# A ViT tower of two layers on one core: the class token's expert tile ahead of routing

## The chip, the cores and the metric

One core of one Trainium2 chip. The time is that of one launch on the device in microseconds, the median of several runs. The engines are TensorE (PE in the profile), VectorE (DVE), ScalarE (ACT), GpSimd (POOL) and SyncE (SP), which here only issues transfers. Each works through its own instructions in order and waits on semaphores.

## The reference

128 images of 3 x 84 x 84 give six tokens each of width 256: a class token in front (cls_tok, the same for all images), four tokens from four windows of nine patches, and a second class token from a cross attention over the four. Then two layers with residuals, each on a layer norm:

```python
h = tokeniser(x)                     # patch conv, kv product of 36 patches, local attention, (128, 5, 256)
h = concatenate([broadcast(cls_tok), h], axis=1)            # (128, 6, 256)
h = h + attention(ln(h))             # causal over the 6 tokens, 16 heads, linear bias
h = h + ternary_ffn(ln(h))
h = h + gated_linear_attention(ln(h))    # a state that runs over the tokens in order
h = h + experts(ln(h))
# experts: key = floor(x @ wr + br) mod 8; y = relu(x @ W1[key] + b1[key]) @ W2[key] + b2[key]
```

Both attentions look backwards only, so the first token's row depends on cls_tok alone and is equal in all 128 images; so is its expert.

## The kernel before

Partitions are images (P = 128); S = 6 is the number of tokens. A tile is the 128 x 256 values of one token.

**Tokeniser, about 10 to 250 us.** Each of the 36 patches goes through the steps CP (GpSimd copies it out of a strip of the image), XT (TensorE transposes it), CA and CB (the patch convolution, ten matmuls of 256 columns), BS, RS, XH (layer norm on VectorE and GpSimd), HT (transpose) and KV (product with la_wkv, four matmuls of 512 columns). For each window W0 to W7 and L0 to L4 do the local attention and its products. X0, X1, X2 make the last token from the four windows.

**Layers.** Step S1 to S11 of a token are the two attentions and the ternary part: S1 transposes h, S2 makes q, k, v, A1 to A3 the causal attention on VectorE, S3 and S4 its projection, S5 and S6 the ternary product, S7 and S8 the products of the second layer, G1 to G3 its attention (G3a, the decay of the state vd, on GpSimd for the last two tokens), S10 and S11 its projection. S11b writes the normalised row of the token, S11a its key.

**The order.** The dictionary ORDER names the steps of each engine in the order in which they are issued, `KV.35` being the KV step of patch 35. It is written out by hand for every engine; a step waits for what it reads through semaphores, and everything behind it on its engine waits too. In the order of TensorE the last KV product is followed by the products of the last two window tokens, then by X1, X2 and all of token 5.

**Routing, about 361 to 378 us.** When all six rows are there (L1415), VectorE turns the keys into experts, TensorE counts and ranks the 768 rows by expert (L1050 to L1054), VectorE makes the slots, GpSimd scatters the six tiles into sorted_rows in DRAM (L763), padded so that each group of 128 rows has one expert. NT, the number of such groups in the worst case, is 13.

**Expert tiles, to the end.** For each group: W1 and W2 of its expert (1 MB each) come in over SP's queue, hidden (L1074) does 32 matmuls of 128 columns, VectorE and ScalarE the bias and RELU, output (L1087) 16 of 256 columns, VectorE adds the residual, GpSimd scatters the rows to the output. The first two groups are gathered from on-chip rows by 0/1 matmuls (gather, L1061), the others are read back from sorted_rows. Group 0 is known to start with expert 0, so its weights are loaded by constant (L457).

**First transfers.** SP issues, in this order: conv_w, strip 0, the small vectors, strip 1, w_qkv, la_wkv, the second layer's weights, strip 2, cls_tok and class_emb, twelve broadcast vectors (bcs_in), the ternary weight, la_wq and ga_wq, the other weights. The broadcast vectors are first read by C1a on VectorE (L1201) and S1a on GpSimd (L721).

**Products without use.** FILL: five matmuls of 512 columns ahead of the ranking and three ahead of gather(0), to keep TensorE busy; their result is overwritten.

## Time and profile before

| | us |
|---|---|
| median of 3 runs (lowest, highest) | 488.81 (488.8, 489.77) |
| the profiled execution, its own time | 486.63 |
| its span, first to last instruction | 484.5 |

| engine | busy us | share of the span | instructions |
|---|---|---|---|
| TensorE, matmuls | 418.6 | 86% | 2005 |
| VectorE | 280.0 | 58% | 641 |
| GpSimd | 186.3 | 38% | 305 |
| ScalarE | 153.6 | 32% | 407 |

The page gives shares over the whole span. They are averages over stages with different limits, so the views below are taken by stretches. "Idle before" is the time an engine stood still ahead of an instruction, with the one that released it. The granted clock is given as a share of 2.4 GHz, so 0.5 is 1.2 GHz; in the first 16 us it is given as 1.00 while the durations of the matmuls are those of the lower clock. In the order of time, rows with several instructions merge neighbours, and the shape is that of the first.

### The profile page before, as it was taken

Reading aid. Unit: us, or ns where it says so; the run is one execution under the profiler, and the core shown is the slowest. Engines: PE = TensorE matmul, PEld = TensorE weight load, DVE = VectorE, ACT = ScalarE, POOL = GpSimd, SP = SyncE. Lnnn points to the kernel's source line nnn. Section 1 sums busy time; section 2 is a strip of 40 time slices with the busy share of each in tenths; the row PEclk is TensorE's granted clock in tenths of the full one; section 3 lists DMA queues with packets and bytes.
Section 4 is the critical chain, followed back from the end, with each engine's and each line's share of the span. In section 5 each row is a group of like instructions: output and inputs, shape, how many; then the busy total and the mean of one; then the engine's idle time right before and its main releaser. Section 6 shows DMA issues by size and latency. Waiting matters only on the chain.

```text
span 484.5 us, 6610 instructions
## 1 busy us (share of the span) xinstructions
PE 418.6 (86%) x2005; PEld 305.3 (63%) x2005; DVE 280.0 (58%) x641; ACT 153.6 (32%) x407; POOL 186.3 (38%) x305
## 2 busy tenths in 40 slices
PE   3979999999999999999986786469069979999995
PEld 2756766776776575776742534353036978999994
DVE  0126238753577688998887869865964223233232
ACT  3223454545444655553335220005200112112111
POOL 2418452556565455653553421033922200110111
PEclk9989999999999999999997858698667999999999
DMA  8979953300000000000000510000003869999990
GB/s 326 387 205 268 160 171 137 122 40 1 1 2 0 0 1 2 0 1 1 1 2 1 166 37 0 1 0 1 0 0 97 216 203 359 351 365 353 344 361 21
DMA packets 36539, 57.01 MB, mean 118 GB/s; under 512 B 4607, under 2 KB 27487, under 8 KB 36512
## 3 DMA queue, kind: packets, MB, share of 16 engines
q1 hardware_dynamic: 33680, 52.69, 34.3%
q0 software_dynamic: 1104, 2.37, 1.9%
q10 hardware_dynamic: 1728, 1.63, 1.1%
q8 instruction: 13, 0.21, 0.2%
q14 instruction: 14, 0.11, 0.1%
HBM read 50.84 MB, written 6.69 MB: 119 GB/s over the span
## 4 chain that ended last, share of the span: by engine, by line
PE 68%; DVE 7%; DMA 6%; POOL 6%; SPq 6%; issue 3%; ACT 2%; POOLq 0%; ACTq 0%; DVEq 0%
PE pKV L782 16%; PE pConv L852 13%; PE pM L782 11%; PE pM L1095 7%; PE pXm L838 3%; PE pT L795 2%; DMA sorted_rows<-pay,sloti 2%; PE pHT L788 2%; DMA bc_aq<-in_L_ffn_act_scale 2%; DMA arena<-in_L_ffn_W 2%; PE pXm L1083 2%; PE pHT L1083 2%; PE pConv L1083 2%; PE pXl L1083 2%; PE pT L788 2%
## 5 line engine op out<-in xcount | busy, mean ns | idle before, releaser
L852 PE MATMUL pConv<-cwT,xTm 128*128 128x256 f32 x288 | 76.4, 393 | 0.8 <-ACT pe_sb L510 0.8
L782 PE MATMUL pKV<-la_wkv,xhT 128*128 128x512 f32 x144 | 67.8, 593 | 0.3 <-ACT pay L558 0.3
L852 PEld LDWEIGHTS pConv<-cwT,xTm 128*128 128x128 f32 x288 | 53.5, 198 | 15.4 <-issue 10.0
L1095 PE MATMUL pM<-arena,kv 128*128 128x256 f32 x208 | 47.1, 379 | 0.0
L770 POOL DMA_INDIRECT out<-kv x13 | 12.6, 972 | 89.5 <-DVE kv L1482 89.5
L1095 PEld LDWEIGHTS pM<-arena,kv 128*128 128x128 f32 x208 | 38.5, 190 | 4.7
L516 ACT ACTIVATE xhT<-pHT,vecT 128x128 f32<-128x128 f32 x72 | 29.1, 457 | 33.5 <-PE pKV L782 31.4
L681 POOL TENSOR_TENSOR red_sum<-red_sum,pe_sb 128x256 f32<-128x256 f32 x32 | 26.2, 818 | 33.4 <-ACT pe_sb L510 33.4
L782 PEld LDWEIGHTS pKV<-la_wkv,xhT 128*128 128x128 f32 x144 | 25.6, 190 | 19.9 <-issue 19.2
L1193 DVE BATCH_NORM_STATS2 bnp<-pe_sb 128x6 f32<-128x256 f32 x36 | 15.2, 421 | 37.4 <-ACT pe_sb L510 37.0
L670 POOL COPY xp<-arena 128x588 f32<-128x588 f32 x36 | 25.7, 719 | 28.3 <-PE pXl L838 23.5
L625 ACT ACTIVATE kv<-pXl,kv 128x128 f32<-128x128 f32 x26 | 8.1, 364 | 86.0 <-PE pXl L1083 86.0
L1472 DVE TENSOR_SCALAR kv<-pXm,kv 128x128 f32<-128x128 f32 x26 | 7.9, 346 | 41.7 <-PE pXm L1083 41.6
L656 POOL TENSOR_SCALAR rs_h<-mv_h 128x1 f32<-128x1 f32 x24 | 7.7, 321 | 56.8 <-DVE mv_h L1133 56.7
L1198 DVE TENSOR_SCALAR pe_sb<-pe_sb,mvp,rsp 128x256 f32<-128x256 f32 x36 | 17.2, 478 | 20.6 <-POOL rsp L657 20.5
L529 ACT COPY kv<-pKV 128x512 f32<-128x512 f32 x36 | 21.0, 583 | 24.0 <-PE pKV L782 24.0
L510 ACT COPY pe_sb<-pConv 128x256 f32<-128x256 f32 x36 | 13.4, 372 | 46.7 <-PE pConv L852 46.5
L838 PE MATMUL pXm<-cst,xp 128*128 128x128 f32 x144 | 22.8, 282 | 3.4 <-POOL xp L670 2.6
L588 ACT COPY xT<-pT 128x256 f32<-128x256 f32 x24 | 9.0, 374 | 52.3 <-PE pT L788 29.8
L838 PEld LDWEIGHTS pXm<-cst,xp 128*128 128x128 f32 x144 | 18.1, 145 | 10.3 <-issue 4.0
L501 ACT COPY xTm<-pXm 128x512 f32<-128x512 f32 x36 | 21.2, 589 | 8.0 <-PE pXm L838 6.8
L788 PE MATMUL pT<-cst,xh 128*128 128x128 f32 x26 | 6.4, 337 | 18.7 <-DVE xh L1397 17.2
(248 smaller groups left out, 878.0 us busy)
## 6 DMA issues: line engine op xcount, KB each, us to landing
arena<-in_L_ffn_W SPq DMA_DIRECT2D x26, 1024.0 KB, 7.4
arena<-in_x SPq DMA_DIRECT2D x6, 1764.0 KB, 8.7
sorted_rows<-kv SPq DMA_DIRECT2D x1, 3334.5 KB, 30.5
kv<-in_L_ffn_b SPq DMA_DIRECT2D x13, 128.0 KB, 5.1
kv<-sorted_rows ACTq DMA_DIRECT2D x11, 128.5 KB, 5.3
kv<-sorted_rows SPq DMA_DIRECT2D x11, 128.0 KB, 6.3
w_qkv<-in_L_attn_W_qkv SPq DMA_DIRECT2D x1, 768.0 KB, 10.4
kv<-in_L_tok_conv_w SPq DMA_DIRECT2D x1, 588.0 KB, 4.5
```

Of the source, the lines that this page charges most:

```text
L501: a.copy(xTm[:, i % 2, :], pXm[0:P, :]).then_inc(s["xm_ready"], 1)
L516: ins = a.activation(xhT[:, k, :], pHT[:, k * P:(k + 1) * P], ACT.Identity, scale=vecT[:, 4 + k:5 + k], bias=vecT[:, 6 + k:7 + k])
L529: a.copy(kv[:, i % KVRING, :], pKV[:, :]).then_inc(s["kv_ready"], 1)
L670: g.tensor_copy(xp[:, i % 2, :].rearrange("p (r w) -> p r w", w=PS), strip[:, b, :, col:col + PS]).then_inc(s["xp_ready"], 1)
L681: g.tensor_tensor(red_sum[:, :], red_sum[:, :], src, ALU.add).then_inc(s["red_added"], 1)
L782: ins = pe.matmul(dst, lhs(k), w[:, k, n0:n1], start=(k == 0), stop=(k == KC - 1))
L788: ins = pe.transpose(dst_bank[:, at + k * P:at + (k + 1) * P], src[:, k * P:(k + 1) * P], ident)
L838: ins = pe.transpose(dst, xp[:, i % 2, c * P:c * P + k], ident)
L852: ins = pe.matmul(pConv[:, 0:C], l, cwT[0:k, c, :], start=(c == 0), stop=(c == NCH - 1))
L1083: ins = pe.matmul(hid[pair][:, (c % 2) * P:(c % 2 + 1) * P], w1b[b][:, k, c * P:(c + 1) * P], xsT[b][:, k * P:(k + 1) * P], start=(k == 0) ...
L1095: ins = pe.matmul(yb[b][:, 0:C], hT[:, c, :], w2b[b][:, c, :], start=(c == 0), stop=(c == FC - 1))
L1198: v.tensor_scalar(pe_sb[:, i % RING, :], pe_sb[:, i % RING, :], mvp[:, i % RING, 0:1], rsp[:, i % RING:i % RING + 1], ALU.subtract, ALU.mu ...
```

## The change

1. The first token is taken out of the routing (T0 = 1, NS = 5): counting, ranking, scatter, gather run over five tiles and NT is 12 in place of 13. Its 128 rows are a tile of their own with one expert, whose number VectorE finds ahead of the others (K0). SP reads it and loads that expert's W1, b1, W2, b2 (w0_in). TensorE transposes the rows (E0), does the hidden products (E1.0 to E1.3) and the output products (E2.0 to E2.3) between the steps of the last patches; ScalarE does bias and RELU, GpSimd and VectorE the residual. SP stores the result to the output directly. Group 0 and its loads (expert 0) follow when that is done.
2. The first transfers are reordered: la_wkv ahead of strip 1, the ternary weight, la_wq, ga_wq and the second layer's weights ahead of the broadcast vectors. S2a.0 and S2b.0 on VectorE wait for these vectors.
3. Products without use: 9 and 14 matmuls of zeros (128 columns) ahead of and behind the transposes of conv_w, and steps F.n, n matmuls of 128 columns each, in TensorE's order behind KV.35: 177 in all. The fills ahead of the ranking and of gather(0) stay.
4. ORDER is written anew for all engines. On VectorE the centring of w_qkv (Z3) comes ahead of S1.0, and C1a behind XH.4 in place of XH.2. Behind the last patch, W5.3, W7.3, W6.3 come ahead of S10.2 and S11.2, and S2b.5 ahead of S2a.5. The transfer of the late constants waits for the third window's sum alone.

Of ORDER only the part of TensorE from KV.32 on is shown.

```diff
-NT = (P * S - E) // P + E
+T0 = 1
+NS = S - T0
+NT = (P * NS - E) // P + E
+NPAIR = (NT - 3) // 2
+NLAST = range(2 + 2 * NPAIR, NT)
...
-FILL = {"rank": 5, "take": 3}
+FILL = {"consts": 9, "strip": 14, "rank": 5, "take": 3}
...
     "pe": """
...
+CB.32 KV.28 W5.2 XT.35 CA.33 CB.33 W6.2 HT.29 CA.34 E0.0 CB.34 W7.2 S1.3 HT.30 CA.35 KV.29 S2a.3 S2b.3 KV.30 HT.31 CB.35 S3.2 KV.31 HT.32 E1.0 S4.2
+KV.32 W1.3 S3.3 W2.3 S4.3 HT.33 E1.1 S5.2 E1.2 KV.33 HT.34 E1.3 S6.2 KV.34 HT.35 E2.0 S5.3 E2.1 S6.3 KV.35 E2.2 S7.2 E2.3 S7.3 S8d.2 S8a.2 S8b.2 S8c.2
+F.1 S8b.3 S8a.3 S8d.3 S8c.3 W3.3 F.1 W4.3 F.14 W5.3 F.6 W7.3 F.2 W6.3 S10.2 F.1 S11.2 F.4 S10.3 F.6 X1.0 S1.4 S11.3 X2.0 S2b.4 S2a.4 S1.5 F.1 S2b.5
+S2a.5 F.52 S3.4 F.1 S4.4 F.7 S3.5 F.1 S4.5 S5.4 F.6 S6.4 F.5 S7.4 F.1 S5.5 S8d.4 S6.5 S8a.4 F.1 S8c.4 S8b.4 S7.5 F.2 S8a.5 S8d.5 S8c.5 S8b.5 F.57
+S10.4 F.1 S11.4 F.1 S10.5 F.5 S11.5
 """,
     "dve": """
-BS.0 XH.0 BS.1 S1.0 XH.1 Z3.0 BS.2 XH.2 C1a.0 BS.3 C1b.0 BS.4 XH.3 Z5.0 XH.4 Z4.0 BS.5 XH.5 BS.6 XH.6 BS.7 XH.7 BS.8 W0.0 XH.8 W1.0 BS.9 XH.9 BS.10
...
+            sp.dma_start(la_wkv[:, :, :], wsrc("L0_tok_la_wkv")).then_inc(s["wkv_in"], 16)
             load_strip(1)
             for t, n, name in first_weights[0:1]:
-                sp.dma_start(t, wsrc(n)).then_inc(wt_in[name], 16)
-            sp.dma_start(la_wkv[:, :, :], wsrc("L0_tok_la_wkv")).then_inc(s["wkv_in"], 16)
-            for t, n, name in first_weights[1:6]:
                 sp.dma_start(t, wsrc(n)).then_inc(wt_in[name], 16)
             load_strip(2)
             sp.dma_start(h[:, 0, :], everywhere(ap["cls_tok"][0, 0, :])).then_inc(s["clstok_in"], 16)
             sp.dma_start(h[:, S - 1, :], everywhere(ap["L0_tok_class_emb"])).then_inc(s["clstok_in"], 16)
+            sp.dma_start(tw_raw.bitcast(I32), ap["L0_ffn_ternary_weight"].rearrange("(k p) n -> p k n", p=P)).then_inc(s["tern_in"], 16)
+            for t, n, name in first_weights[6:] + first_weights[1:6]:
+                sp.dma_start(t, wsrc(n)).then_inc(wt_in[name], 16)
             for n, src, w in bc_names:
                 sp.dma_start(bc[n][:, :], everywhere(ap[src])).then_inc(s["bcs_in"], 16)
-            sp.dma_start(tw_raw.bitcast(I32), ap["L0_ffn_ternary_weight"].rearrange("(k p) n -> p k n", p=P)).then_inc(s["tern_in"], 16)
-            for t, n, name in first_weights[6:]:
-                sp.dma_start(t, wsrc(n)).then_inc(wt_in[name], 16)
             for t, n in weights:
...
-            sp.wait_ge(s["aggT_T"], NW)
+            sp.wait_ge(s["agg_ready"], NW - 1)
             sp.dma_start(late, ap["constants"][:, C_WIDTH:]).then_inc(s["late_in"], 16)
...
+            sp.wait_ge(s["key0_ready"], 1)
+            e0 = sp.value_load(expert0[0:1, 0:1], min_val=0, max_val=E - 1)
+            sp.dma_start(w1b[0], ap["L1_ffn_W1"][bass.ds(e0, 1)].rearrange("e (k p) n -> p (e k) n", p=P)).then_inc(s["w0_in"], 16)
+            sp.dma_start(b1s[0], vecT[:, bass.ds(e0 * FC + NVEC, FC)]).then_inc(s["w0_in"], 16)
+            sp.dma_start(w2b[0], ap["L1_ffn_W2"][bass.ds(e0, 1)].rearrange("e (c p) n -> p (e c) n", p=P)).then_inc(s["w0_in"], 16)
+            sp.dma_start(rest[1][:, 0:C], ap["L1_ffn_b2"][bass.ds(e0, 1)].partition_broadcast(P).rearrange("p e n -> p (e n)")).then_inc(s["w0_in"], 16)
+
+            sp.wait_ge(s["hid0_done"], 4)
+            load_w1(0, 0)
+            sp.wait_ge(s["hid0_ready"], 4)
+            load_b1(0, 0)
+            sp.wait_ge(s["out0y_done"], 1)
+            load_w2(0, 0)
+            sp.wait_ge(s["aggT_T"], NW)
+            load_b2(0, 0)
+            sp.wait_ge(s["y0_ready"], 1)
+            sp.dma_start(out.rearrange("b s c -> s b c")[0], ysb[0]).then_inc(s["cls_out"], 16)
             sp.wait_ge(s["tiles_ready"], 1)
...
+                elif kind == "E0":
+                    a.wait_ge(s["x0_T"], 1)
+                    a.wait_ge(s["agg_ready"], NW - 1)
+                    a.copy(xsT[0], pXl[:, 0:C]).then_inc(s["x0_ready"], 1)
+                elif kind == "E1":
+                    a.wait_ge(s["w0_in"], 64)
+                    a.wait_ge(s["hid0_done"], i + 1)
+                    for c in (2 * i, 2 * i + 1):
+                        ins = a.activation(hT[:, c, :], (pXl if i % 2 else pConv)[:, (c % 2) * P:(c % 2 + 1) * P], ACT.Relu, bias=b1s[0][:, c:c + 1])
+                    ins.then_inc(s["hid0_ready"], 1)
...
+                elif kind == "E3":
+                    g.wait_ge(s["w0_in"], 64)
+                    g.wait_ge(s["tok_ready"], 1)
+                    g.wait_ge(s["agg_ready"], NW - 1)
+                    g.tensor_tensor(ysb[0], pay[:, 0, C:2 * C], rest[1][:, 0:C], ALU.add).then_inc(s["y0_res"], 1)
...
+            def spin(n):
+
+                for _ in range(n):
+                    pe.matmul(pXm[:, 0:P], blank[:, 0:P], blank[:, 0:P], start=True, stop=True)
+
+            pe.wait_ge(s["set_g"], READY["zeros"])
+            spin(FILL["consts"])
...
+            spin(FILL["strip"])
...
+                elif kind == "E0":
+                    pe.wait_ge(s["tok_ready"], 1)
+                    pe.wait_ge(s["xl_ready"], NPATCH)
+                    turn(pay[:, 0, 0:C], pXl).then_inc(s["x0_T"], 1)
+                elif kind == "E1":
+                    if i == 0:
+                        pe.wait_ge(s["w0_in"], 64)
+                        pe.wait_ge(s["x0_ready"], 1)
+                        pe.wait_ge(s["pe_ready"], NPATCH)
+                    if i >= 2:
+                        pe.wait_ge(s["hid0_ready"], i - 1)
+                    for c in (2 * i, 2 * i + 1):
+                        for k in range(KC):
+                            ins = pe.matmul((pXl if i % 2 else pConv)[:, (c % 2) * P:(c % 2 + 1) * P], w1b[0][:, k, c * P:(c + 1) * P],
+                                            xsT[0][:, k * P:(k + 1) * P], start=(k == 0), stop=(k == KC - 1))
+                    ins.then_inc(s["hid0_done"], 1)
+                elif kind == "E2":
+                    pe.wait_ge(s["hid0_ready"], 4)
+                    for c in (2 * i, 2 * i + 1):
+                        ins = pe.matmul(pConv[:, 0:C], hT[:, c, :], w2b[0][:, c, :], start=(c == 0), stop=(c == FC - 1))
+                    if i == FC // 2 - 1:
+                        ins.then_inc(s["out0y_done"], 1)
                 elif kind == "F":
-                    pe.matmul(pXm[:, :], ident, w_qkv[:, 0, 0:512], start=True, stop=True)
+                    pe.wait_ge(s["xm_ready"], NPATCH)
+                    for _ in range(i):
+                        pe.matmul(pXm[:, 0:P], ident, w_qkv[:, 0, 0:P], start=True, stop=True)
...
-            for t in range(S):
-                ins = pe.matmul(pM1[:, 0:E], ones, hot[:, t * E:(t + 1) * E], start=(t == 0), stop=(t == S - 1))
+            for t in range(NS):
+                ins = pe.matmul(pM1[:, 0:E], ones, hot[:, t * E:(t + 1) * E], start=(t == 0), stop=(t == NS - 1))
...
+                elif kind == "K0":
+                    key_floor(slice(0, 1))
+                    v.tensor_scalar(expert0[:, :], keyi[:, 0:1], E - 1, None, ALU.bitwise_and).then_inc(s["key0_ready"], 1)
+                elif kind == "E2":
+                    v.wait_ge(s["out0y_done"], 1)
+                    v.wait_ge(s["y0_res"], 1)
+                    v.tensor_tensor(ysb[0], ysb[0], pConv[:, 0:C], ALU.add).then_inc(s["y0_ready"], 1)
+
+            def key_floor(c):
+
+                link(v.tensor_tensor(keys[:, c], keys[:, c], rs_["h3"][:, c], ALU.mult))
+                link(v.tensor_scalar(keys[:, c], keys[:, c], bc["br"][:, 0:1], None, ALU.add))
+                link(v.tensor_copy(keyi[:, c], keys[:, c]))
+                link(v.tensor_copy(keyf[:, c], keyi[:, c]))
+                link(v.tensor_tensor(keyg[:, c], keyf[:, c], keys[:, c], ALU.is_gt))
+                link(v.tensor_tensor(keyf[:, c], keyf[:, c], keyg[:, c], ALU.subtract))
+                link(v.tensor_copy(keyi[:, c], keyf[:, c]))
```

## Rows read from the trace of the kernel before

**Rows 1.** The trace by stages: busy time and (instructions) of each engine, clock, DMA

```profile
core 0: us, PE busy (x) PEld busy (x) DVE busy (x) ACT busy (x) POOL busy (x), PEclk, DMA share, GB/s
0.00:48.00 48.00, 36.09 (x147) 26.11 (x148) 13.71 (x33) 14.21 (x36) 20.59 (x44) 0.96 0.93 298
48.00:250.00 202.00, 199.34 (x884) 137.74 (x884) 139.26 (x319) 98.21 (x254) 105.66 (x186) 1.00 0.15 39
250.00:318.00 68.00, 47.01 (x162) 27.83 (x161) 57.27 (x112) 14.36 (x38) 17.67 (x27) 0.75 0.11 37
318.00:361.00 43.00, 22.84 (x83) 12.90 (x82) 29.98 (x47) 10.56 (x27) 22.70 (x28) 0.76 0.00 0
...
378.00:484.50 106.50, 97.35 (x670) 90.56 (x669) 31.72 (x95) 16.26 (x52) 13.64 (x14) 1.00 0.88 285
```

**Rows 2.** TensorE's waits: line, who released it, us in total, times, longest

```profile
PE pT L788 <- DVE xh L1397: 17.2, 2, 15.1
PE pT L795 <- DVE arena L1181: 6.6, 1, 6.6
...
PE pT L788 <- DVE w_qkv L1220: 3.3, 1, 3.3
...
PE pXm L838 <- POOL xp L670: 2.6, 2, 2.1
```

**Rows 3.** TensorE in order of time, the start: start, us, line, count, [idle before]

```profile
13.46 3.06 PE L852 MATMUL pConv<-cwT,xTm 128*128 128x256 f32 x8
...
17.51 1.97 PE L852 MATMUL pConv<-cwT,xTm 128*128 128x256 f32 x8
...
29.55 3.59 PE L852 MATMUL pConv<-cwT,xTm 128*128 128x256 f32 x8
```

**Rows 4.** VectorE in order of time, the start

```profile
26.44 0.43 DVE L1130 BATCH_NORM_STATS2 bn_h<-pay 128x6 f32<-128x256 f32 x1 [5.44 <-DMA pay<-in_L_tok_class_emb]
...
36.40 0.15 DVE L1205 TENSOR_SCALAR qscale<-bc_aq 128x1 f32<-128x1 f32 x1 [5.31 <-DMA bc_aq<-in_L_ffn_act_scale]
```

**Rows 5.** TensorE in order of time, the middle

```profile
248.14 1.96 PE L782 MATMUL pKV<-la_wkv,xhT 128*128 128x512 f32 x4 [0.35 <-ACT pay L558]
...
300.54 5.49 PE L782 MATMUL pM<-w_qkv,xT 128*128 128x512 f32 x8 [0.46 <-ACT xT L588]
...
326.93 3.34 PE L782 MATMUL pM<-w_vg,xT 128*128 128x512 f32 x4
...
356.08 2.08 PE L782 MATMUL pM<-w_out,xT 128*128 128x256 f32 x4 [0.46 <-ACT xT L588]
```

**Rows 6.** Stage view of one stretch, columns as in rows 1

```profile
252.80:317.90 65.10, 44.77 (x152) 26.59 (x151) 54.57 (x109) 13.24 (x35) 17.08 (x25) 0.74 0.12 38
```

**Rows 7.** TensorE in order of time, the expert loop

```profile
413.73 1.05 PE L1083 MATMUL pXm<-kv,arena 128*128 128x128 f32 x8
...
417.52 3.62 PE L1095 MATMUL pM<-arena,kv 128*128 128x256 f32 x16
420.98 1.05 PE L1083 MATMUL pXm<-kv,arena 128*128 128x128 f32 x8
```

**Rows 8.** The chain that ended last: routing and scatter; start, us, what

```profile
365.74 1.50 PE pM L1050 x12
...
376.89 0.97 POOL sorted_rows L763
...
378.17 11.20 DMA sorted_rows<-pay,sloti
```

**Rows 9.** The page's DMA issues: KB each, us to landing

```profile
arena<-in_L_ffn_W SPq DMA_DIRECT2D x26, 1024.0 KB, 7.4
```

**Rows 10.** Order of time: the last patch's transposes, the first token's row, one key operation

```profile
217.67 0.63 PE L838 MATMUL pXm<-cst,xp 128*128 128x128 f32 x4
...
219.71 0.41 DVE L1408 TENSOR_SCALAR pay<-pay,mv_h,rs_h 128x256 f32<-128x256 f32 x1
...
364.05 0.17 DVE L1418 CAST keyi<-keys 128x6 int32<-128x6 f32 x1
```

More of the change, by code:

```diff
@@ L113 @@
-W1.1 KV.15 CA.20 XT.22 W2.1 CB.20 HT.16 S4.0 CA.21 XT.23 CB.21 KV.16 XT.24 CA.22 HT.17 CB.22 KV.17 CA.23 XT.25 CB.23 HT.18 S5.0 CA.24 CB.24 XT.26
-HT.19 CA.25 KV.18 CB.25 HT.20 S6.0 KV.19 CA.26 S1.1 CB.26 W3.1 KV.20 HT.21 S7.0 S2a.1 W4.1 HT.22 S8d.0 KV.21 S8b.0 S8a.0 W5.1 KV.22 S8c.0 HT.23 XT.27
-W7.1 S2b.1 HT.24 W6.1 S3.1 CA.27 S4.1 KV.23 CB.27 W1.2 S10.0 KV.24 S5.1 HT.25 S11.0 W2.2 HT.26 XT.28 KV.25 S6.1 XT.29 CA.28 HT.27 KV.26 S7.1 CB.28
-S8a.1 S8b.1 S8c.1 S8d.1 KV.27 CA.29 XT.30 CB.29 XT.31 S1.2 CA.30 CB.30 XT.32 S2a.2 W3.2 CA.31 W4.2 CB.31 XT.33 S2b.2 S10.1 HT.28 CA.32 XT.34 W5.2
@@ L117 @@
[L117 to L120 removed]
+XT.0 P1.0 CA.0 XT.1 CB.0 XT.2 CA.1 CB.1 XT.3 Z3.0 XT.4 CA.2 HT.0 CB.2 KV.0 XT.5 CA.3 HT.1 CB.3 KV.1 CA.4 XT.6 CB.4 HT.2 S1.0 P2.0 Z4.0 XT.7 CA.5 HT.3
@@ new lines @@
+CA.23 HT.19 CB.23 KV.18 CA.24 XT.26 HT.20 CB.24 KV.19 CA.25 S8c.0 CB.25 HT.21 KV.20 CA.26 S8d.0 S3.1 W3.1 KV.21 S4.1 HT.22 CB.26 W4.1 HT.23 S8b.0
+KV.22 S5.1 XT.27 W5.1 S6.1 KV.23 XT.28 S7.1 HT.24 W6.1 XT.29 S8a.1 W7.1 S8c.1 W1.2 S8d.1 W2.2 S8b.1 HT.25 KV.24 S10.0 CA.27 CB.27 KV.25 HT.26 S11.0
+CA.28 KV.26 CB.28 S10.1 HT.27 XT.30 CA.29 S11.1 KV.27 S1.2 CB.29 S2b.2 CA.30 XT.31 CB.30 XT.32 S2a.2 XT.33 CA.31 W3.2 CB.31 W4.2 HT.28 CA.32 XT.34
+CB.32 KV.28 W5.2 XT.35 CA.33 CB.33 W6.2 HT.29 CA.34 E0.0 CB.34 W7.2 S1.3 HT.30 CA.35 KV.29 S2a.3 S2b.3 KV.30 HT.31 CB.35 S3.2 KV.31 HT.32 E1.0 S4.2
@@ L175, in constants @@
     late[:, L_U:L_U + P] = np.triu(np.ones((P, P)), 1)
-    late[:, L_EXP:L_TILE] = np.tile(np.arange(E), S)
+    late[:, L_EXP:L_TILE] = np.tile(np.arange(E), NS)
     late[:, L_TILE:] = np.repeat(np.arange(NT), E)
@@ L636, in _ @@
                 tile(b, b, 16)
-            with a.Fori(0, (NT - 3) // 2) as i:
+            with a.Fori(0, NPAIR) as i:
                 for b in range(2):
@@ L640, in _ @@
                     load_rest(b, 2 * i + 2 + b, 16 * i + 16)
-            tile(0, NT - 1, 16 * ((NT + 1) // 2))
-            load_rest(0, NT - 1, 16 * ((NT - 1) // 2))
+            for n in NLAST:
+                tile(n % 2, n, 16 * (n // 2 + 1))
+                load_rest(n % 2, n, 16 * (n // 2))
         @block.gpsimd
@@ L1106, in _ @@
             output(1, 1, 16, True)
[L1107 removed]
+            with pe.Fori(0, NPAIR) as i:
                 for b in range(2):
@@ L1112, in _ @@
                     output(b, n, 16 * i + 32, False)
-            hidden(0, NT - 1, 16 * ((NT + 1) // 2), False)
-            output(0, NT - 1, 16 * ((NT + 1) // 2), False)
+            for n in NLAST:
+                hidden(n % 2, n, 16 * (n // 2 + 1), False)
+                if n < NT - 1:
+                    turn_rows(1 - n % 2, 16 * ((n + 1) // 2))
+                output(n % 2, n, 16 * (n // 2 + 1), False)
         @block.vector
@@ L1497, in _ @@
                     finish(1 - b, n - 1, 16 * i + (32 if b else 16))
-            tile(0, NT - 1, 16 * ((NT + 1) // 2))
-            finish(1, NT - 2, 16 * ((NT - 1) // 2))
-            finish(0, NT - 1, 16 * ((NT + 1) // 2))
+            for n in NLAST:
+                tile(n % 2, n, 16 * (n // 2 + 1))
+                if n < NT - 1:
+                    rows(1 - n % 2, n + 1)
+                finish((n - 1) % 2, n - 1, 16 * ((n - 1) // 2 + 1))
+            finish((NT - 1) % 2, NT - 1, 16 * ((NT - 1) // 2 + 1))
 def kernel(**inputs):
```

137 lines of the change are left out of this document (69 added, 68 removed).

## The prediction

> **What bounds the kernel now.** I read the stages first [rows 1], then TensorE's waits [rows 2], then the order of time at the two places where it waits, and last the steady loop at the end.
>
> In [rows 1] the reader sees five stages. From 48 to 250 us TensorE is busy 199.3 of 202 us at the full clock of 2.4 GHz: patch convolutions and key/value products fill it, and work added there is paid for in full. From 378 to the end it is busy 97 of 106 us: the expert tiles. From 250 to 318 it is busy only 47 of 68 us while VectorE is busy 57, and its mean clock is 0.75; from 318 to 361 it is busy 23 of 43. The first 48 us hold 12 us of idle TensorE. So there are two places with room, the start and the middle, and two where TensorE sets the pace.
>
> [Rows 2] names the holes: 17.2 us behind y (L1397), 6.6 behind the weighed values (L1181), 3.3 behind the centred w_qkv (L1220), 2.6 behind the patch copies (L670).
>
> The expert loop repeats exactly: a hidden group starts at 413.73, its output group at 417.52, the next hidden group at 420.98 [rows 7], 7.25 us a tile, with no waits. In it 34 matmuls of 128 columns take 3.79 us, 0.111 us each at full clock, and 16 of 256 columns take 3.46 us.
>
> **One tile less at the end.** NT falls from (768-8)/128+8 = 13 to (640-8)/128+8 = 12, whatever the routing. The loop is 7.25 us a tile [rows 7], so **-7.25**. Nothing hides it: TensorE is the pace there. If the transfers (1 MB twice a tile) were the real pace, a tile less would save them too, so the two bounds are 7.0 and 7.6.
>
> **The same tile, added early.** E0, E1, E2 issue 2 transposes (0.22), 32 matmuls (3.56) and 16 (3.46) [rows 7]. E0, E1.0-3, E2.0 and E2.1 stand ahead of the last KV product, in the saturated stage: 0.22 + 3.56 + 1.73 = **+5.5**. The other 1.73 fall behind it, where TensorE waits anyway [rows 1], at no cost; without that cover +1.7. ScalarE adds 8 RELUs and one copy, GpSimd one add, VectorE one add and the eight small operations of K0, 0.2 us each [rows 10]; all three have room before 250 [rows 1].
>
> The early tile adds a wait: E1.0 waits for four loads (w0_in), with KV.32 and all later conv work queued behind it. SP issues them after the last patch copy, the third window's sum and K0. K0 stands behind XH.29, that is near HT.29. Between XT.35 and E1.0 stands some 19 us of TensorE work by the durations of [rows 3, 5, 7]; K0 is done some 5 us into it. Two loads of 1 MB at 7.4 us to landing [rows 9], issued one behind the other, take about 10. That leaves 3 to 4 us. In the trace of before XT.35 stands at 217.67 and the first token's normalised row is written at 219.71 [rows 10], 2 us behind it, which still leaves 2. I take 0; the upper bound is about 5.
>
> **The start.** Three stalls go. (a) VectorE's S1.0 waits 5.44 us for the class embedding [rows 4] with the w_qkv centring behind it, and TensorE's S1.0 waits 3.3 for that [rows 2]. The new order centres first and turns h later, after KV.2: -3.3. The eight conv matmuls behind it run at the low clock, 3.59 against 1.97 [rows 3]: -1.6. (b) C1a waits 5.31 us for the last broadcast vector [rows 4], and GpSimd waits with it. The vectors now land later still, since three more loads of 256 KB stand ahead of them, but only S2a, C1a and S1a need them, behind XH.4; -0.5 of GpSimd's 2.6 [rows 2] goes. (c) The zero products keep TensorE busy ahead of the first transposes. The conv matmuls at 13.46 take 3.06 against 1.97 [rows 3]: up to -1.1 if the clock is up by then. The price: 14 of them take 1.6 us at full clock but 3.1 at half, and only 2.1 us are idle there [rows 2]: 0 to +1.0, I take +0.5. Sum **-6.0**, between -2 (a late transfer stalls the new order as well) and -7.
>
> On (c) the rows show that everything up to 13.46 runs at the low clock and the matmuls at 17.51 at the high one [rows 3]. The Trainium skill (TensorE: Matmul & The Clock Gate, Part 4: PE-mode transpose) says that a transpose "doesn't count as PE-busy the same way". By that rule the ten weight transposes between the two sets of fill undo them, and the start is -4.9 in place of -6.0; that would be case D below. The trace fits it but doesn't prove it, since there are idle stretches too.
>
> **The middle.** From the last KV product (ends 250.1 [rows 5]) to the end of the last weighed values at 317.9 pass 67.8 us. VectorE is busy 54.57 us of the 65.1 from 252.8 on [rows 6]; of the other 10.5 some 2.5 are gaps of a few tens of ns between its 109 operations, 8 are waits for TensorE, ScalarE or GpSimd. Two things feed those waits: TensorE at half clock (the eight matmuls at 300.54, four of 512 and four of 256 columns, take 5.49 [rows 5]; at full clock four of 512 take 1.96, so the eight some 2.9) and the class-token chain (W3 to X2) standing behind other products. The new order puts W5, W7 ahead of S10 and S11 and fills the gaps (F.14, F.6, F.2). The floor is VectorE: 0.65 (ScalarE's copy) + 54.6 + 2.5 + 0.4 (E2.0) = 58.2, a gain of 9.6. I leave 3 us of waits in it: **-6.6**, between 0 and -9.6. What is late next there is VectorE itself, dense.
>
> Then 318 to 361. The products at 326.93 take 3.34 where 1.96 is the full-clock price [rows 5]; F.7, F.6, F.5 stand in gaps of 0.5 to 1.3 us just ahead: **-1.3** (0 to -1.4). The 15.1 us hole behind it [rows 2] is GpSimd's decay of vd and VectorE's fold, untouched. F.57 (6.3 us) covers its first half only; the clock will be down again when S10.4 comes, as it is now (2.08 for four products of 256 at 356.08 [rows 5], against 0.87 in a stream). There F.1, F.1, F.5 run at 0.22 each, 1.5 us, and the waits beside them hide about 0.8: **+0.7** (to +1.5; or -2.0 if the clock holds).
>
> All F steps together are 177 small products: 19.6 us at full clock, 39 at half. They are in TensorE's own order, so what isn't covered by a wait delays the chain. F.52 stands in the 6.6 us hole [rows 2], 5.8 us of it, and that hole grows when TensorE gets ahead, so it is covered.
>
> **Routing and scatter.** Counting and ranking run over 5 tiles in place of 6: ten matmuls in place of the twelve that take 1.50 [rows 8], and the same again in the ranks: **-0.5**. The scatter's last two issues stand 1.28 us apart, and the last lands 11.2 us after its issue [rows 8]; one fewer: **-1.3**, between -0.7 (bandwidth shared with expert weights) and -2. The gathers are shorter too, which only moves TensorE's arrival at the same landing.
>
> **The sum.** -6.0 + 5.5 - 6.6 - 1.3 + 0.7 - 0.5 - 1.3 - 7.25 = -16.75. The profiled execution has a span of 484.5 and took 486.63; the runs have a median of 488.81, so 2.2 more. Span 467.8, profiled time 469.9, median **472.0**.
>
> **The rivals.**
> A, *the middle keeps its shape*: fills can't hold the clock and other waits take the place of those removed. For it: VectorE is the denser engine there [rows 1]. Against: 8 us of its idle time are waits. Start -3, middle 0, 326.93 unchanged, fills +1.5: -3+5.5+1.5-0.5-1.3-7.25 = -5.05, 483.8.
> B, *all goes through*: no waits left on VectorE (-3.0), and the clock holds to S11.5 (-2.7): 466.3. For it: F.57 halves the idle stretch. Against: 9 us of it stay.
> C, *the early weights come late*: E1.0 stalls the conv stage by some 4 us: 476.0. It decides once K0 lies over 3 us behind HT.29.
> D, *the clock at the start*: it stays low (1.2 GHz) until the conv matmuls at 13.46, as in [rows 3], because the fill is cut by the transposes and by idle time; the 1.1 us don't come: 473.1.
> E, *slower than before*: the fills, counted and not conditional, run at half clock ahead of a chain that would have been ready. Their full price at half clock is 39 us against 41 us of TensorE idle time between 250 and 361 [rows 1]. The kernel is slower once 17 us of them are uncovered, nearly half. Against it: the two large ones (109 of 177) stand in the two large holes.
> F, *no change*: gains of the tail eaten by the early tile and nothing else gained: 7.25+1.8 against 5.5+1.5+2, about 488.8.
>
> **How the numbers follow.** Forecast 0.53, A 0.13, B 0.14, C 0.08, D 0.08, E 0.03, F 0.01. Faster by over 0.2% (about what these runs can tell from no change) is all but E and F: 0.96; same 0.01; slower 0.03. The low end takes B in, nearly (466.5); the high end takes C and D and the bad halves of start and middle (478.5) and leaves out most of A, E and F.
>
> **What would show it.** Right: 12 hidden groups 7.25 us apart; E1 before the last KV product with no wait on w0_in; no wait of 3 us on w_qkv near 26; VectorE busy over 90% from the last KV product to the last weighed values; S2b.5 and S2a.5 in under 3 us before that. Wrong: a wait of TensorE at E1.0; a last KV product later than 251; S3.4 or S10.4 arriving while a fill still runs; the two-clock stretch at 326.93 still there.

## The result and the profile after

The changed kernel takes 461.94 us (median of 4 runs, 461.32 to 462.35; the kernel before beside it 488.81, 482.19 to 489.77), 0.949 of before with an interval of 0.940 to 0.959. The forecast was 472.0, range 466.5 to 478.5: the sign was right, but the time lies 10.1 us below the forecast and below its range. The profiled execution took 461.32 with a span of 459.5, so the gain in span is 25.0 us in place of 16.75. Its stages, columns as in [rows 1]:

```profile
0.00:48.00 48.00, 45.89 (x232) 35.85 (x233) 13.08 (x33) 18.91 (x48) 23.62 (x50) 1.00 0.91 292
48.00:250.00 202.00, 200.50 (x909) 140.45 (x907) 148.03 (x335) 96.83 (x255) 104.98 (x187) 1.00 0.21 57
250.00:318.00 68.00, 63.38 (x411) 50.90 (x408) 56.92 (x119) 13.86 (x36) 18.18 (x33) 1.00 0.05 17
318.00:361.00 43.00, 38.71 (x233) 28.63 (x232) 32.51 (x71) 9.74 (x25) 22.01 (x22) 1.00 0.08 28
378.00:459.50 81.50, 76.17 (x513) 71.07 (x511) 25.01 (x73) 12.54 (x40) 11.69 (x12) 0.98 0.92 312
```

Read the clock column against [rows 1]: 1.00 in the two middle stages where it was 0.75 and 0.76. TensorE's busy time there rose from 47 to 63 us and from 23 to 39, and nearly all of what came in is fill. Its waits, in answer to [rows 2]:

```profile
PE pT L829 <- DVE xh L1481: 3.2, 2, 2.5
PE pT L829 <- DMA kv<-sorted_rows: 3.1, 1, 3.1
```

The 17.2 us behind y (L1397, now L1481) are 3.2. Of the 6.6 us behind the weighed values (L1181, now L1259) 0.2 are left: the fill stands in them. A wait that a fill covers has not gone from the chain; what the fill buys is the clock of the products behind it. In the order of time, TensorE around the two large fills (steps F at L941):

```profile
289.74 11.78 PE L941 MATMUL pXm<-w_qkv,cst 128*128 128x128 f32 x104
301.68 2.50 PE L836 MATMUL pT<-cst,arena 128*128 128x128 f32 x20 [0.16 <-DVE arena L1259]
...
316.06 1.88 PE L823 MATMUL pM<-w_vg,xT 128*128 128x512 f32 x4
...
327.31 12.89 PE L941 MATMUL pXm<-w_qkv,cst 128*128 128x128 f32 x114
342.70 0.44 PE L829 MATMUL pT<-cst,xh 128*128 128x128 f32 x2 [2.50 <-DVE xh L1481]
342.98 0.39 PE L941 MATMUL pXm<-w_qkv,cst 128*128 128x128 f32 x2
343.61 1.13 PE L823 MATMUL pM<-w_out,xT 128*128 128x256 f32 x4 [0.24 <-ACT xT L611]
```

The first and the fourth line hold the error of the forecast. F.52 is 52 matmuls in the code and 104 in the trace; F.57 is 114. **One f32 matmul leaves two records.** A record takes 0.113 us at full clock, so a fill step of n costs 0.226 n, not 0.111 n. F.52 takes 11.8 us, and F.57 takes 12.9 of a 15.1 us hole. Added up from ORDER, the F steps are 176 matmuls, not 177; the trace has 352 records of them, 39.8 us at full clock. The transposes (f32) and the bf16 products leave one record each. So most counts in the part on the kernel before are records: a patch convolution is five matmuls in the code (ten records), KV two (four), hidden 16 (32), output 8 (16).

In these lines S10.4 is the pair of transposes at 342.70 and S11.4 the product with w_out at 343.61; the "four products of 256" that the prediction puts at S10.4 are S11.4's.

Where the 25.0 us of span come from, by milestones of the two profiled executions; the last column is the forecast term.

| stretch | before | after | change | forecast |
|---|---|---|---|---|
| start to the end of the last KV product | 250.1 | 245.8 | -4.3 | -0.5 (-6.0 start, +5.5 early tile) |
| to the end of the last weighed values | 67.8 | 61.6 | -6.2 | -6.6 |
| to the start of S10.4 | 37.0 | 35.3 | -1.7 | -1.3 |
| S10.4 to the end of S11.5 | 6.0 | 4.6 | -1.4 | +0.7 |
| to the first slots | 9.6 | 9.1 | -0.5 | -0.5 |
| to hidden(2), the first group read back | 27.3 | 25.4 | -1.9 | -1.3 |
| to the end of the last output | 81.2 | 72.4 | -8.8 | -7.25 |

Behind the last output lie 0.2 us less than before. Three rows are off by over 1 us: the first by 3.8, the one from S10.4 by 2.1, the last by 1.55. The experiments are about these.

The column "before" is one profile. Two runs below, with two fills and with all fills on the old order, have the same work up to 304 us, and their last KV product ends at 251.2 and 253.5, the stretch behind it takes 65.1 us in both. There the clock came back at another place, as at the product with mod_w, first in the kernel before, then with two fills, which stand behind it:

```profile
280.48 2.08 PE L782 MATMUL pKV<-mod_w,k 128*128 128x256 f32 x4 [1.17 <-ACT k L569]
```

```profile
281.57 1.13 PE L782 MATMUL pKV<-mod_w,k 128*128 128x256 f32 x4 [1.17 <-ACT k L569]
```

So the first two rows are sure only in their sum: -10.5, and -8.9 or -11.3 against those two profiles, where the forecast had -7.1.

### The profile page after: what moved, and what is told of

The parts are those of the page before. It is cut to its first block, busy times and chain, and to the rows that moved or that the text cites. A ratio compares the mean times of both kernels' runs of the same rounds, so it can differ in the third digit from the quotient of the medians.

```text
span 459.5 us, 7349 instructions
## 1 busy us (share of the span) xinstructions
PE 438.6 (95%) x2391; PEld 340.1 (74%) x2391; DVE 279.4 (61%) x641; ACT 154.4 (34%) x412; POOL 182.6 (40%) x304
## 4 chain that ended last, share of the span: by engine, by line
PE 72%; DVE 14%; POOL 6%; issue 3%; DMA 3%; ACT 1%; SPq 0%; POOLq 0%; DVEq 0%; ACTq 0%
PE pConv L901 16%; PE pKV L823 15%; PE pM L823 9%; PE pM L1169 9%; PE pXm L887 3%; PE pHT L829 2%; DMA sorted_rows<-pay,sloti 2%; PE pConv L1157 2%; PE pXl L1157 2%; PE pHT L1157 2%; PE pXm L1157 2%; POOL vd L777 2%; DVE att L1218 2%; PE pXm L860 2%; DVE prod L1217 2%
## 5 line engine op out<-in xcount | busy, mean ns | idle before, releaser
L901 PE MATMUL pConv<-cwT,xTm 128*128 128x256 f32 x288 | 73.9, 381 | 0.8 <-ACT vecT L555 0.7
L823 PE MATMUL pKV<-la_wkv,xhT 128*128 128x512 f32 x144 | 67.8, 593 | 0.0
L901 PEld LDWEIGHTS pConv<-cwT,xTm 128*128 128x128 f32 x288 | 50.8, 190 | 13.5 <-issue 8.5
L1169 PE MATMUL pM<-arena,kv 128*128 128x256 f32 x192 | 44.5, 386 | 0.0
L941 PEld LDWEIGHTS pXm<-w_qkv,cst 128*128 128x128 f32 x352 | 41.6, 192 | 2.2 <-issue 2.0
L941 PE MATMUL pXm<-w_qkv,cst 128*128 128x128 f32 x352 | 43.1, 276 | 0.0
L1169 PEld LDWEIGHTS pM<-arena,kv 128*128 128x128 f32 x192 | 36.4, 195 | 4.7
L1271 DVE BATCH_NORM_STATS2 bnp<-pe_sb 128x6 f32<-128x256 f32 x36 | 15.1, 419 | 28.8 <-ACT pe_sb L533 28.6
L1276 DVE TENSOR_SCALAR pe_sb<-pe_sb,mvp,rsp 128x256 f32<-128x256 f32 x36 | 17.8, 494 | 17.4 <-POOL rsp L692 17.1
L692 POOL TENSOR_TENSOR rsp<-rsp,mhalf 128x1 f32<-128x1 f32 x36 | 22.3, 619 | 3.0
L887 PE MATMUL pXm<-cst,xp 128*128 128x128 f32 x144 | 21.6, 273 | 0.0
## 6 DMA issues: line engine op xcount, KB each, us to landing
sorted_rows<-kv SPq DMA_DIRECT2D x1, 3078.0 KB, 25.4
```

The lines of the kernel that those rows point to most:

```text
L692: return g.tensor_tensor(dst, dst, mhalf[:, 0:dst.shape[1]], ALU.pow)
L823: ins = pe.matmul(dst, lhs(k), w[:, k, n0:n1], start=(k == 0), stop=(k == KC - 1))
L887: ins = pe.transpose(dst, xp[:, i % 2, c * P:c * P + k], ident)
L901: ins = pe.matmul(pConv[:, 0:C], l, cwT[0:k, c, :], start=(c == 0), stop=(c == NCH - 1))
L941: pe.matmul(pXm[:, 0:P], ident, w_qkv[:, 0, 0:P], start=True, stop=True)
L1169: ins = pe.matmul(yb[b][:, 0:C], hT[:, c, :], w2b[b][:, c, :], start=(c == 0), stop=(c == FC - 1))
```

## The experiments

All medians were taken beside the kernel before on the same chip, where that one had 486 to 488 us. The changed kernel run again had 461.72 (460.59 to 462.9) and 463.15 (461.78 to 464.21) on two chips, the bases for differences below 1%; it was not run on the chip of the old transfers, of all fills on the old order, of the early tile twice and of the early W1. Milestones are from each run's profiled execution.

> The changed kernel once more, on this chip, as the base of the runs beside it. Both theories: within 0.3% of 461.9 us.

> The changed kernel again, as the base on the chip of the two beside it: within 0.3% of 461.8 us.

### The fills: none, or half of the large ones

```diff
-S2a.5 F.52 S3.4 F.1 S4.4 F.7 ...   (every F.n of ORDER)
+S2a.5 S3.4 S4.4 ...
```

> The changed kernel without the steps F.n behind the last patch (the zero products at the start stay). Theory 1, a fill of 128 columns is two records and takes 0.22 us at full clock, so F.52 and F.57 cover their holes and hold the clock up to S11.5: without them the stretch from the last weighed values to S11.5 goes back from 39.7 to about 43 us, the class-token chain ahead of it loses 1 to 2 more, total about +5, 467 us, and the granted clock is 0.5 at S3.4 and at S10.4. Theory 2, the fills do what the prediction said (0.11 us each, clock down again in the big holes) and the gain of 3.3 us there comes from the new order: about +1.3, 463 us.

Measured 468.33 us (466.98 to 468.93), 0.960 of before [0.955, 0.964]. Theory 1 is right: the fills are worth 6.4 us. The same places as above:

```profile
304.27 4.64 PE L836 MATMUL pT<-cst,arena 128*128 128x128 f32 x20 [11.75 <-DVE arena L1259]
...
318.84 3.25 PE L823 MATMUL pM<-w_vg,xT 128*128 128x512 f32 x4
...
347.03 0.69 PE L829 MATMUL pT<-cst,xh 128*128 128x128 f32 x2 [15.13 <-DVE xh L1481]
348.18 2.07 PE L823 MATMUL pM<-w_out,xT 128*128 128x256 f32 x4 [0.46 <-ACT xT L611]
```

Each product behind a wait runs at half clock again: the transposes 4.64 in place of 2.50, the product of token 4 3.25 in place of 1.88, S11.4 2.07 in place of 1.13. The stretch from the last KV product to the last weighed values takes 64.7 us in place of 61.6: the fills are worth 3.1 there. The hole ahead of S3.4 has grown from 6.6 to 11.75 us, since TensorE now gets ahead of VectorE; that F.52 fits is owed to the new order.

```diff
-F.52 ... F.57
+F.26 ... F.28
```

> The changed kernel with F.52 and F.57 cut to F.26 and F.28, which is the cover the prediction had reckoned with (5.9 and 6.3 us). Theory 1: the clock falls in what is left of both holes (6 and 9 us), S10.4 to S11.5 run at half clock with the fills F.1, F.1, F.5 at 0.43 each: +3 us, 465 us. S3.4 at half clock costs nothing, VectorE being later. Theory 2 (half cover is enough, the clock holds): no change, 462.

Measured 465.88 us (465.07 to 466.83), 0.956 [0.951, 0.961]. This kernel has the cover that the forecast reckoned with, about 6 us in each hole, and it is what the forecast foresaw: a wait of 5.95 us ahead of S3.4, one of 8.91 ahead of S10.4, and S10.4 and S11.4 at half clock.

```profile
289.47 5.97 PE L941 MATMUL pXm<-w_qkv,cst 128*128 128x128 f32 x52
301.38 4.64 PE L836 MATMUL pT<-cst,arena 128*128 128x128 f32 x20 [5.95 <-DVE arena L1259]
...
328.89 6.42 PE L941 MATMUL pXm<-w_qkv,cst 128*128 128x128 f32 x56
344.21 0.69 PE L829 MATMUL pT<-cst,xh 128*128 128x128 f32 x2 [8.91 <-DVE xh L1481]
...
345.36 2.08 PE L823 MATMUL pM<-w_out,xT 128*128 128x256 f32 x4
```

The stretch up to the last weighed values stays at 61.5 us, but from there to S10.4 it is 37.1 in place of 35.3: the transposes at half clock make TensorE late, it reaches the last weighed values 2.0 us after VectorE has written them, and a fill (F.7) stands in between. Without any F step that stretch is 37.1 too: there, half of each large fill gave nothing.

### The fills on the old order

Two fills, then all of them, in the kernel before:

```diff
-S2a.5 S2b.5 S3.4 ... S8b.5 S10.4 S11.4 S10.5 S11.5
+S2a.5 S2b.5 F.28 S3.4 ... S8b.5 F.57 S10.4 S11.4 S10.5 S11.5
```

> The kernel before, its order untouched but for two fills: 28 small f32 products (6.3 us at the full clock) in the 6.6 us hole ahead of S3.4, 57 (12.9 us) in the 15.1 us hole ahead of S10.4. Theory 1, a fill holds the clock by itself, whatever the order: the products behind S3.4 and the projections behind S10.4 run at the full clock, the stretch from the last weighed values to the end of S11.5 goes from 43.0 to about 40.5 us, the last KV product stays at 250.1, and the time is about 484 us. Theory 2, the fills only work in the new order (in the old one other waits let the clock drop again or the fill itself delays the chain): 486.5 or more. Rival 3, longer than before: 28 products at half clock take 12.6 us in a hole of 6.6 and cost 6: about 492.

Measured 486.46 us beside 486.27, ratio 1.002 [0.999, 1.005]: no change. In the profile the stretch from the last KV product to the end of S11.5 is 107.4 in place of 110.8, but only 0.7 of that lies behind the last weighed values; the rest lies ahead of the first fill, so the fills did not make it. The last KV product came 1.1 us later. The expectation of 484 was wrong: the times show no gain.

> The kernel before with 28 small products ahead of S3.4 and, from there on, every fill that the changed kernel has (1, 7, 1, 6, 5, 1, 1, 2, 57, 1, 1, 5), its own steps in their own order. With two fills alone the stretch from the last weighed values to the end of S11.5 stayed at 42.3 us. Theory 1, the small fills between the steps keep the clock through the short waits: that stretch is 39.5 to 40 us as in the changed kernel, some 5.5 us less than before in all from the last KV product to S11.5. Theory 2, the order matters, not the small fills: 42 us again or more, since each of them stands ahead of a step that is ready.

Measured 484.76 us beside 487.12, ratio 0.995 [0.992, 0.998]; the part from the last weighed values to the end of S11.5 takes 41.2 us. Theory 1 half: the small fills do hold the clock in the short gaps (the product of token 4 takes 1.88), but S11.4 was at half clock (2.07). That part is 43.0 in the old order without fills, 41.2 with them, 43.3 in the new order without fills and 39.9 with them: the fills give 1.9 and 3.4 us. Of the difference of 1.5 us, 1.2 is the clock at S11.4 (see the last section), so that the fills need the new order is not shown for this part. Ahead of 304 us no run has fills in the old order, and there the question stays open.

### The start: fills of zeros, and the order of the transfers

```diff
-FILL = {"consts": 9, "strip": 14, "rank": 5, "take": 3}
+FILL = {"consts": 0, "strip": 0, "rank": 5, "take": 3}
```

> The changed kernel without the 9 and 14 zero products at the start. If they bring the clock up early, the convolutions from 12.4 on run at half clock until about 16 again: +1.5 us, less 0.6 because the first transposes needn't wait for the fill: +0.9, 462.9. If the transposes between undo them, or the start is hidden behind transfers: -0.6 to 0, 461.6.

Measured 466.84 us (464.74 to 467.31), 0.956 [0.951, 0.961]. The last KV product ends 2.6 us later, over twice what the forecast allowed at most (1.1). TensorE in order of time, first the changed kernel, then this one:

```profile
1.28 4.21 PE L860 MATMUL pXm<-kv 128*128 128x128 f32 x18 [1.28 <-POOL kv L695]
5.28 2.67 PE L872 MATMUL pM<-cst,kv 128*128 128x128 f32 x10
7.78 3.29 PE L860 MATMUL pXm<-kv 128*128 128x128 f32 x28
...
12.44 1.10 PE L901 MATMUL pConv<-cwT,xTm 128*128 128x256 f32 x4 [0.75 <-ACT vecT L555]
```

```profile
10.34 1.11 PE L887 MATMUL pXm<-cst,xp 128*128 128x128 f32 x4 [2.19 <-POOL xp L705]
...
12.38 2.05 PE L901 MATMUL pConv<-cwT,xTm 128*128 128x256 f32 x4 [0.58 <-ACT vecT L555]
```

The first fill runs at half clock (0.23 us a record), the second at the full one (0.117), with ten transposes between them; without the fills the first conv products take 2.05 in place of 1.10, and full speed comes at 17.8 us. The 14 matmuls of the second fill cost 3.3 us, where the forecast had 1.6 by the same miscount; it was free all the same, since the first conv product starts at 12.44 with them and at 12.38 without. The remaining 3 us of this run's loss in the profile lie later, where its work is the changed kernel's: 1.2 at S11.4 (half clock, see the last section) and 1.7 from hidden(2) on, in waits for W1 and W2. Neither is shown to come from the start.

The order of before, in words:

```diff
+bcs (twelve broadcast vectors), then the ternary weight, la_wq, ga_wq;
+the second layer's weights ahead of strip 2; la_wkv behind strip 1
```

> The changed kernel with the first transfers in the order of before (the broadcast vectors ahead of the ternary weight and la_wq, the second layer's weights ahead of strip 2). Theory 1, the order of the transfers carries the start beyond what the fills of zeros give (those were worth 2.6 us at the last KV product): VectorE waits again for the class embedding, patches start later, the last KV product comes 3 us later and the time is about 465. Theory 2, VectorE's new order (centring first, C1a behind XH.4) alone takes the waits away, whatever the transfers' order: within 0.5 us of 461.8.

Measured 472.08 us (471.31 to 472.96), 0.969 [0.964, 0.973]: 10.4 us above the 461.72, three times Theory 1's price. The last KV product ends at 255.7, later than in the kernel before. One wait of TensorE carries most of it, and behind it GpSimd's:

```profile
PE pM L976 <- POOL kv L732: 7.2, 1, 7.2
```

```profile
38.49 0.61 POOL L731 CAST kv<-kv 128x512 f32<-128x512 int32 x1 [7.41 <-DMA kv<-in_L_ffn_ternary_weight]
```

GpSimd's new order takes the ternary weight apart ahead of most of the first window's work. With the old transfers it isn't there, GpSimd waits 7.4 us, and patch copies and sums stand behind it. That is another wait than Theory 1 had named. So the new order needs the new transfers. Whether they would give something with the old order was not tried.

### The early tile: away, twice, three times

```diff
-T0 = 1
+T0 = 0      (E0 to E3 and K0 taken out of ORDER; six tiles routed, 13 groups)
```

> The changed kernel with the first token back in the routing (T0 = 0, 13 groups, no E and K steps), new order, transfers and fills kept. Theory 1 (tile paid in full early, 5.5 us ahead of the last KV product, and saved with its share of scatter and gather late, 9 to 10 us): +4 us, 466. Rival (the early tile stands in waits of TensorE that the layers leave, and costs little): up to +9, 471. Other rival (it costs more than 5.5, the steps of VectorE and ScalarE beside it delaying the last window): +2, 464.

Measured 471.67 us (471.06 to 471.84), 0.967 [0.963, 0.972]. Its last KV product ends at 244.3 in place of 245.8: the early tile costs **1.5 us** there, not 5.5. The stretch to the last weighed values is 60.6 in place of 61.6, so its part behind the last KV product costs 1.0, where the forecast had 0. Behind S11.5 it saves 11.3 (0.3 to the slots, 2.1 to hidden(2), 8.9 to the end), where the forecast had 9.05. S11.4 took 2.07 here, with F.57 and the wait behind it unchanged; these 1.2 us are not the tile's (last section).

```diff
-for c in (2 * i, 2 * i + 1):
+for c in (2 * i, 2 * i + 1) * 2:     (* 3 in the other)
```

> The changed kernel with the hidden products of the early tile issued twice (16 f32 products of 128 columns more, 32 records, 3.6 us at full clock), nothing else. Theory 1, TensorE sets the pace up to the last KV product, so that added work is paid in full, as forecast: the last KV product 3.6 us later and the time about 465.4. Theory 2, from the run without the early tile (its 5.5 us moved that point by 1.5): the layer steps of tokens 2 and 3 have waits that the added work fills, part of it is free: 461.8 to 463.5.

> The changed kernel with the hidden products of the early tile issued three times (64 records more, 7.1 us at full clock). From the run without the early tile and the one with these products twice, the waits ahead of the last KV product hold some 5.5 us in all: of the first 5.5 us 1.5 were paid, of the next 3.6 some 1.9. Theory 1, a stock of waits that is used up once: the last 3.6 us are paid in full, the last KV product at about 251.4 and the time about 468.4. Theory 2, added work there always costs about half: 249.7 and about 467.

Measured 464.81 us (463.64 to 465.67) and 469.54 (467.5 to 470.88). TensorE between 200 and 245 us without the early tile, with it, and twice:

```profile
200.00:245.00 45.00, 40.33 (x176) 26.44 (x174) 35.10 (x92) 18.22 (x46) 19.42 (x39) 1.00 0.14 49
```

```profile
200.00:245.00 45.00, 44.17 (x216) 31.75 (x215) 36.88 (x98) 20.32 (x53) 19.42 (x37) 1.00 0.24 77
```

```profile
200.00:245.00 45.00, 45.00 (x239) 33.77 (x238) 35.38 (x94) 20.24 (x53) 19.10 (x37) 1.00 0.20 65
```

The last KV product ends at 244.3, 245.8, 247.8 and 251.3 for 0, 5.5, 9.1 and 12.6 us of added work. The steps are 1.5 of 5.5, 2.0 of 3.6, 3.5 of 3.6. That is Theory 1 of the last expectation: a stock of waits, some 5.5 us, used up once and then paid in full. Profiles with the changed kernel's work up to there end the last KV product between 245.3 and 246.0, so the steps are larger than their scatter. The waits are for VectorE and ScalarE, in the last window (W1.3) and in tokens 2 and 3 (S6.2), such as these without the early tile:

```profile
229.85 0.44 PE L816 MATMUL pHT<-cst,pay 128*128 128x128 f32 x2 [1.05 <-DVE pay L1304]
...
238.75 0.39 PE L810 MATMUL pM<-twT,xT 128*128 128x256 bf16 x2 [1.57 <-DVE xT L1421]
```

### The tail

Four attempts on the 3.1 us wait for the first rows read back, none with a gain.

```diff
 hidden(1, 1, 16, False)
+for _ in range(12):
+    pe.matmul(yb[1][:, 256:256 + P], ident, w_qkv[:, 0, 0:P], start=True, stop=True)
 turn_rows(0, 16)
```

> The changed kernel plus 12 small f32 products (2.7 us at the full clock) ahead of the transposes of the first group read back, where TensorE waits 3.06 us for its rows at 376.7 and the granted clock then reads 0.51 and 0.64 for 4 us. Theory 1, the wait costs the clock behind it: output(1) takes 3.6 in place of 4.7 us and the kernel gains about 1 us: 460.9. Theory 2, the pace from there on is that of the transfers of W1 and W2 (1 MB each): output(1) gets shorter but the next weights are waited for by as much, no change: 461.9. Theory 3, the fill itself stands in the way: 462.5.

Measured 462.71 us (461.92 to 463.24). output(1) takes 3.62 in place of 4.73 and hidden(2) starts 0.9 earlier, but hidden(4) starts at 396.1, where the changed kernel has 396.3. The two repeats of the changed kernel had output(1) at 3.62 without any fill, hidden(2) at 380.6 and 381.2 and hidden(4) at 396.0 and 396.3. That is Theory 2 by the profiles; by the times, 1.0 us above the 461.72 with ranges that overlap, Theory 3 isn't excluded.

```diff
-for load in (load_w1, load_b1, load_w2, load_b2):
+for load in (load_w1, load_b1, load_b2):       (load_w2(e1, 1) behind load_x(2, 0))
```

> The changed kernel with the load of the second group's W2 (1 MB) moved behind the scatter and the first rows read back. Theory 1, the last scatter's 10.9 us to landing is bandwidth shared with the expert weights: it lands some 2 us earlier, and so does the first group read back, 460.0. Theory 2, the scatter's time is its own (128 rows of 1 KB, one descriptor each): it lands as before, and W2 of group 1 arrives later: output(1) waits for it and the time is 462 to 465.

Measured 465.03 us (461.13 to 465.71). The last scatter lands 7.53 us after its issue, in place of 10.85, 10.24 and 11.10 in the three profiles of the changed kernel. So its time isn't its own, against Theory 2 (whose rows are 513 values in the code, 2 KB and not 1); but W2 is then waited for (and 1.2 us of this run's length is the clock at S11.4, see the last section):

```profile
380.32 5.28 PE L1170 MATMUL pM<-arena,kv 128*128 128x256 f32 x16 [4.02 <-DMA arena<-in_L_ffn_W]
```

```diff
-turn_rows(0, 16)
 output(1, 1, 16, True)
+turn_rows(0, 16)
```

> The changed kernel with only the swap: output(1) ahead of the transposes of group 2's rows, SP's order unchanged (with the early W1 the kernel was 2.8 us longer, since scatter and rows landed later). Theory 1, TensorE's 3.1 us wait is filled, and hidden(2) then waits for W1 of group 2, issued at about 376 and 1 MB long: it starts at 379.7 to 380.5 in place of 381.8, the clock stays up, 460.5. Theory 2, the transfers are the pace from there on: the gain is waited for at output(2) or hidden(3), 461.8.

> The changed kernel with the output products of group 1 ahead of the transposes of group 2's rows, and the load of group 2's W1 issued ahead of the wait for the scatter. Theory 1, TensorE's 3.1 us wait for the first rows read back is filled by the 3.6 us of output(1): hidden(2) starts at about 378.5 in place of 381.8 and the kernel gains 2.5 to 3 us: 459. Theory 2, the early W1 shares the bandwidth with the scatter, which lands later by about what the swap gives: 461.5. Theory 3, the pace of groups 2 and on is that of the transfers, of which the first megabyte now comes earlier: gain kept or less, never more than 3.3.

Measured 464.54 us (463.11 to 465.87) with the swap alone, 464.57 (463.3 to 465.5) with W1 loaded early as well. With W1 loaded early the scatter lands 12.63 us after its issue, and output(2) waits 2.54 for its weights. With the swap alone the wait is now for W1:

```profile
377.98 0.38 PE L829 MATMUL pT<-cst,kv 128*128 128x128 f32 x2
381.80 1.46 PE L1157 MATMUL pXm<-kv,arena 128*128 128x128 f32 x8 [3.44 <-DMA arena<-in_L_ffn_W]
```

From the scatter to hidden(2) the transfers set the pace. No variant was shorter than the changed kernel.

## Why the prediction was off, point by point

The miss is 10.1 us. In the profiled executions 8.25 of it are in the span: 3.8 up to the last KV product, 2.1 from S10.4 to S11.5, 2.15 in the last two rows, 0.2 at the very end, and 0.4 each way in the two rows between. The other 1.8 are the step from span to median: the forecast added 2.1 and 2.2, as the kernel before had them, and the changed kernel had 1.8 and 0.6. Two steps of the prediction failed by mechanism: the cover of the early tile, the larger one, and the price of a fill.

**The price of a fill, a step that failed.** The forecast said "177 small products: 19.6 us at full clock" and "F.57 (6.3 us) covers its first half only; the clock will be down again when S10.4 comes". It counted the matmuls in the code and took the duration of a record, 0.111 us, from the expert loop [rows 7], where it had written "34 matmuls of 128 columns" for what the code of hidden() issues as 16 (and 2 transposes). The 34 records of the rows beside the 16 matmuls of the code would have shown it. With half the large fills the chip did what the sentence says (S11.4 at 2.08, 465.88 us); with the real ones the stretch from S10.4 took 4.6 us where +0.7 had been added to 6.0. That is 2.1 us of the miss, and 1.2 of it came by luck: with the same fill, S11.4 was at half clock in four of fourteen profiles, where the stretch took 5.8 us, and partly in a fifth (last section). The Trainium skill (FP8 and Floating Point Precision, TensorE Precision Notes) says that a true FP32 product takes four passes through the array; as an estimate from that page and the full clock, four passes of 128 columns are 213 ns, and the trace's 0.226 us for one matmul agrees with it.

**The early tile: the step that failed most.** The forecast put it at +5.5 "ahead of the last KV product, in the saturated stage"; measured were +1.5, 4.0 us of the miss, less the 1.0 that its rest costs behind that point, where the forecast had none. Its work was priced rightly, since it was counted in records. The cover was wrong. "In the saturated stage" was read from the order of before, where TensorE is busy 199.3 of 202 us [rows 1]. In the new kernel without the tile, TensorE is busy 40.3 of the 45 us from 200 on, and the tile stands in these waits. Of tokens 2 and 3 the new order moves only S4.3, S5.2, S6.2 and S6.3, one patch ahead; TensorE waits 1.57 and 0.52 us at S6.2 and S6.3. TensorE also gets there some 6 us earlier than before. Which of the two makes the waits was not isolated. How full a stage will be can't be read from the old trace when the order in it is rewritten as well.

**The start** came out near its sum, -4.3 with the early tile, -5.8 without its 1.5, against -6.0, and that is partly luck: against the two other profiles of the old work it is -6.9 and -9.2. Its parts were not right: the fills of zeros gave 2.6 and not 0.6, the rest 3.2 and not 5.4. Case D is refuted: the second fill and the first conv products ran at the full clock behind ten transposes. The Trainium skill (TensorE: Matmul & The Clock Gate, Part 4) says that a transpose "doesn't count as PE-busy the same way"; the ten transposes between the two fills did not undo the first one here.

**The middle** was -6.2 for -6.6 by the profile of before, and would be -3.5 by the two others. After the change, VectorE is busy 49.1 of the 54.6 us from 252.8 to 307.4, and 54.8 of the whole 61.6, 89%, just under the 90% that the prediction named as its sign. So the half of case B that took all waits off VectorE did not happen, and the half by which the clock holds to S11.5 did. The products at 326.93 became 1.88 us and the stretch to S10.4 1.7 shorter, for -1.3.

**Case C** did not happen: the loads for expert 0 are issued at 202.8 to 204.8, E1.0 starts at 225.94 without a wait. **Case E** did not happen, though all fills together cost 39.8 us at the full clock and not 19.6, near the 41 us of idle time that it had named.

**The tail.** Routing was -0.5 as forecast. From the slots to the last output the kernels with 13 groups needed 107.1 to 108.6 us (before: 108.5), the three profiles of the changed kernel 97.4 to 97.9: -10.7 for -8.55. How this splits at hidden(2) is chance: the last row is 72.4 in the changed kernel's first profile, 73.2 and 73.0 in its repeats, which waited for W1 or W2 where the first didn't:

```profile
380.64 1.15 PE L1157 MATMUL pXm<-kv,arena 128*128 128x128 f32 x8 [0.46 <-DMA arena<-in_L_ffn_W]
```

The 7.25 a tile is right: in the first profile the groups follow at 7.25 us to the end. Before waits 1.05 us for W1 ahead of hidden(3), and from hidden(2) to hidden(3) pass 8.56 us; that is 1.3 of the 1.55 in the last row. The forecast took the loop without such waits. What decides them wasn't isolated, so the term that was too small is known and its cause stays open.
